# The recurrence's input of the second half in four items of one chunk, each followed by its chunk's first states

## The edit

The two items `xpB0` and `xpB1` of two chunks each become four of one chunk each, `xpB0` to `xpB3`. They go through the same two work banks. ScalarE makes the first states of a chunk right behind its eviction; before, chunk 0 was made between the evictions of the two items, and chunks 1 to 3 behind both. VectorE's setup of the start and test columns waits for the first of the items instead of the last, the low parts of chunks 0 to 2 stand ahead of the copy of `xp` into the test columns, and that of chunk 3 behind it. The load of `w2` waits for the last two of the items, as it did before.

```diff
-                ["oT3", "xpA1"], ..., ["x1T4", "xpB0", "xpB1"]]
+                ["oT3", "xpA1"], ..., ["x1T4", "xpB0", "xpB1", "xpB2", "xpB3"]]
...
                 elif name == "xp":
-                    if item.name == "xpB1":
-
-                        emptied(act, "xpB0")
-                        first_states(0)
-                    parts_of = [(w, 0, WARM, 0), (w, WARM, TT, WARM)] if item.wide else \
-                        [(2 * w + j, j * TT, TT, WARM + TT) for j in range(2)]
+                    parts_of = [(w, 0, WARM, 0), (w, WARM, TT, WARM)] if item.wide else [(w, 0, TT, WARM + TT)]
...
                     last.then_inc(work_empty[item.use % 2], 1)
+                    if not item.wide:
+
+                        emptied(act, item.name)
+                        first_states(w)
...
-            emptied(act, "xpB1")
-            for m in range(1, DC):
-                first_states(m)
             for s in range(1, STEPS):
...
-            dve.wait_ge(work_full, plan["xpB1"].use + 1)
+            dve.wait_ge(work_full, plan["xpB0"].use + 1)
...
-            state_rest(0, 0, own_cols)
-
-            emptied(dve, "xpB0")
-            emptied(dve, "xpB1")
+            for m in range(DC - 1):
+                state_rest(0, m, own_cols)
+
+            emptied(dve, "xpB2")
+            emptied(dve, "xpB3")
             copy_xp(1)
-            for m in range(1, DC):
-                state_rest(0, m, own_cols)
+            state_rest(0, DC - 1, own_cols)
...
-                if item.wide:
+                if item.wide or item.kind == "xp":
                     return product(bank[:, 0:tokens.stop - tokens.start], weight, col + item.w * P, src, tokens,
                                    waits if item.w == 0 else None)
...
-                    emptied(pe, "xpB0")
-                    emptied(pe, "xpB1")
+                    emptied(pe, "xpB2")
+                    emptied(pe, "xpB3")
```

More of the change, by code:

```diff
@@ L363, in block_kernel @@
                 ["oT0", "qB1"], ["out0"], ["x1T1", "v4"], ["x1T0"], ["oT2", "v5"], ["out2"], ["x1T2"], ["xpA0"],
-                ["oT3", "xpA1"], ["out3"], ["x1T3"], ["xpA2"], ["oT4", "xpA3", "out4"], ["x1T4", "xpB0", "xpB1"]]
+                ["oT3", "xpA1"], ["out3"], ["x1T3"], ["xpA2"], ["oT4", "xpA3", "out4"], ["x1T4", "xpB0", "xpB1", "xpB2", "xpB3"]]
         BLOCK_ORDER = (1, 0, 2, 3, 4)
@@ L497, in _ @@
                 sp.dma_start(w1_raw[:, k, :], w1[k * P:(k + 1) * P, :]).then_inc(w1_in[k], 16)
-            emptied(sp, "xpB0")
-            emptied(sp, "xpB1")
+            emptied(sp, "xpB2")
+            emptied(sp, "xpB3")
             for k in range(DC):
```

## What the kernel has to compute

```python
x = x + attention(cond_scale(x, cond_1024, weight), w_qkv, w_out)   # window of 128 tokens, 16 heads

def recurrence(x, h0, Wx, Wh, b):
    xp = jnp.einsum('ntd,dh->nth', x, Wx) + b
    def step(prev_h, xp_t):
        next_h = jnp.tanh(xp_t + prev_h @ Wh)
        return (next_h, next_h)
    _, h = jax.lax.scan(step, h0, jnp.swapaxes(xp, 0, 1))
    return jnp.swapaxes(h, 0, 1)

x = x + ffn(recurrence(x, cond_1024, Wx, Wh, b), W1, b1, W2, b2)    # 512 -> 2048 (relu) -> 512
```

## Baseline

| what | value |
|---|---|
| time, median of 3 runs | 401.57 us |
| lowest and highest of the 3 | 391.06 and 401.72 us |
| the profiled execution's own time | 391.26 us |
| its span, slowest core (core 2) | 389.5 us, mean granted clock 0.985 |
| core 3 | 386.1 us, clock 0.997 |
| shortest core (core 7) | 384.7 us |
| TensorE busy | 366.6 us, 94% of the span |
| VectorE, ScalarE busy | 247.5 us, 178.0 us |
| matmuls of the recurrence (two lines) | 137.4 and 120.3 us |

### Profiler output for the unedited kernel

One profiled execution on the slowest core, in us unless ns is written; L12 is line 12 of the kernel. 1 busy time (PEld: TensorE's weight loads), 2 busy tenths in 40 slices (PEclk: granted clock), 3 DMA queues, 4 the chain that ended last, 5 costly groups with the idle time before them and its releaser, 6 DMA issues.

```text
span 389.5 us, 6989 instructions; the slowest of 8 cores (384.7 to 389.5 us)
## 1 busy us (share of the span) xinstructions
PE 366.6 (94%) x2678; PEld 327.5 (84%) x2678; DVE 247.5 (64%) x734; ACT 178.0 (46%) x552; POOL 45.6 (12%) x56
## 2 busy tenths in 40 slices
PE   1999989999999888999999999999999999999993
PEld 1599868797778667999999999999998888888872
DVE  0675686756888522688888888888889732333222
ACT  1656546244445434466555656565665233132210
POOL 3700082122223500000000000000000500000000
PEclk9999999999999998899999999999999999999997
DMA  7982000000019501920000000000001000000003
GB/s 216 300 178 99 3 1 2 0 2 2 2 32 314 198 2 44 285 103 3 2 0 3 0 2 3 1 2 2 1 2 28 2 1 0 2 0 0 2 2 114
DMA packets 11385, 18.97 MB, mean 49 GB/s; under 512 B 3952, under 2 KB 3952, under 8 KB 10832
## 3 DMA queue, kind: packets, MB, share of 16 engines
q1 hardware_dynamic: 10464, 17.66, 15.4%
q10 hardware_dynamic: 800, 0.53, 0.5%
q0 software_dynamic: 80, 0.26, 0.3%
HBM read 17.40 MB, written 1.05 MB: 47 GB/s over the span
## 4 chain that ended last, share of the span: by engine, by line
PE 83%; DVE 6%; ACT 4%; issue 3%; DMA 2%; ACTq 0%; DVEq 0%
PE ps L1423 25%; PE ps L1217 12%; PE ps L1219 11%; PE ps L1218 11%; PE ps L1428 9%; PE ps L1354 3%; ACT probs L737 2%; DMA x_nat<-xseq 2%; PE ps L1383 2%; PE ps L1410 2%; PE ps L1318 1%; PE ps L1296 1%; PE ps L1292 1%; DVE row_max L954 1%; PE ps L1364 1%
## 5 line engine op out<-in xcount | busy, mean ns | idle before, releaser
L1423 PE MATMUL ps<-states,w_h_hi 128*128 128x276 f32 (+1 forms) x560 | 137.4, 342 | 1.6 <-DVE states L1029 1.6
L1428 PE MATMUL ps<-states,w_h_lo 128*128 128x138 f32 (+1 forms) x526 | 120.3, 229 | 0.0
L1423 PEld LDWEIGHTS ps<-states,w_h_hi 128*128 128x128 f32 x560 | 104.8, 192 | 2.0 <-issue 1.3
L1428 PEld LDWEIGHTS ps<-states,w_h_lo 128*128 128x128 f32 x526 | 102.4, 195 | 0.0
L761 ACT ACTIVATE states<-pre 128x138 fp32r<-128x138 f32 (+1 forms) x140 | 44.7, 319 | 58.3 <-DVE pre L1022 51.1
L1029 DVE TENSOR_TENSOR states<-pre,states 128x138 fp32r<-128x138 f32 (+1 forms) x144 | 42.8, 297 | 10.9 <-ACT pre L764 10.4
L1016 DVE TENSOR_TENSOR pre<-ps,xp 128x138 f32<-128x138 f32 (+1 forms) x140 | 38.7, 297 | 13.8 <-PE ps L1428 13.7
L779 ACT ACTIVATE hid_tmp<-ps,b_T 128x512 f32<-128x512 f32 x16 | 18.8, 1178 | 57.4 <-PE ps L1219 57.4
L764 ACT ACTIVATE pre<-pre 128x138 f32<-128x138 f32 (+1 forms) x140 | 42.2, 302 | 0.0
L1022 DVE TENSOR_TENSOR pre<-pre,ps 128x138 f32<-128x138 f32 (+1 forms) x140 | 40.9, 292 | 1.2
L737 ACT ACTIVATE probs<-ps,neg_max 128x128 f32<-128x128 f32 x68 | 24.0, 365 | 34.7 <-DVE neg_max L955 29.9
(11 more groups left out here) (205 smaller groups left out, 699.4 us busy)
## 6 DMA issues: line engine op xcount, KB each, us to landing
w_raw<-w SPq DMA_DIRECT2D x8, 1024.0 KB, 14.1
stage_probs<-w_cond SPq DMA_DIRECT2D x4, 256.0 KB, 7.5
stage_own<-w_qkv SPq DMA_DIRECT2D x1, 1024.0 KB, 10.5
stage_q<-w_qkv SPq DMA_DIRECT2D x1, 1024.0 KB, 12.8
stage_v<-w_qkv SPq DMA_DIRECT2D x1, 1024.0 KB, 15.2
stage_probs<-w_out SPq DMA_DIRECT2D x8, 128.0 KB, 3.5
stage_own<-w_x SPq DMA_DIRECT2D x1, 1024.0 KB, 8.1
w_h_raw<-w_h SPq DMA_DIRECT2D x1, 1024.0 KB, 7.7
```

What stands on the lines that cost most here:

```text
L1423: nc.tensor.matmul(sums[m][:, :, cols], w_h_hi[:, k, m * P:(m + 1) * P], now[:, k, :, cols], start=(taken[m] == 0 and not lo_was_first), s ...
L1428: last = nc.tensor.matmul(sums[m][:, 0, cols], w_h_lo_sb[:, k, m * P:(m + 1) * P], now[:, k, 0, cols], start=False, stop=(taken[m] == DC))
```

## Forecast, written ahead of the run

TensorE was taken to set the end where the change acts, starved twice at the handover from `xp` to step 1. From 401.57 us, 1.8 us of waits and 0.4 us of clock were taken off, giving 399.4 us, range 387 to 401.5 us.

## Timing with the edit

New time over old: 0.9895, so faster.

| | before | after |
|---|---|---|
| time, median of 6 runs | 396.41 us | 393.54 us |
| lowest and highest | 390.88 and 403.45 us | 386.80 and 401.35 us |
| the profiled execution's own time | 391.26 us | 386.80 us |
| span of the slowest core | 389.5 us (core 2) | 385.0 us (core 7) |
| spans of the cores | 384.7 to 389.5 us | 382.7 to 385.0 us |

The ratio of the times is 0.9895, with a 95% interval of 0.9872 to 0.9917: the change makes the kernel 1.05% faster, 4.1 us of 391. The timings of either kernel fall into two groups, near 391 and near 402 us before, near 387 and near 400 us after, and the ratio, the profiles and the times of the experiments are of the lower group alone.

What follows compares the result with a forecast made beforehand.

Steps and rivals of the forecast that it cites:

- The waits: Handover from `xp` to step 1: TensorE's idle 1.09 and 0.53 us go, 1.6 up to 1.9 us; 1.8 us booked.
- No new wait for chunk 3: Step 1: chunk 3 ready at 151.9 us (150.26 + 0.58 + 1.06), TensorE asks at some 152.2, so no new wait.
- That the gain lasts: Recurrence behind the handover: dense on TensorE, so the 1.8 us saved should last to the end.
- The clock, mis-sized: Behind the handover, 152 to 156 us: the waits may let TensorE's clock fall; up to 3 us could return, 0.4 taken.
- The sum: Whole kernel: 401.57 - 1.8 - 0.4 = 399.4 us.
- the chances: Whole kernel: faster by over 2% 0.05, within 2% 0.92, slower by over 2% 0.03.
- The way to the other side: Slowest core: new rhythm moves a clock fall there, 3.4 us less the 1.8 saved, so 403.2 us; no own chance given.

Runs made afterwards that it cites:

- the same waiting in one piece of 1.80 us: The changed kernel with its four items, but ScalarE makes all first states behind the last eviction; measured 390.89 and 390.90 us.

## Looking back

### Why the prediction was right in its mechanism and wrong in a size

The main cause of the measured 4.1 us is TensorE's idle time at the handover from `xp` (the recurrence's input) to the recurrence, and it is paid twice: some 2 us as waiting, and some 2 us as a lower clock behind it. With the waits left in place and only filled with useless matmuls, the kernel before takes 389.17 us instead of 391.46 on the same chip (ratio 0.9942, 0.9922 to 0.9961: 2.3 us, with 1.5 to 3.1 us within the interval); the changed kernel takes 386.8 to 387.2.

- **The waits.** The prediction said that idle times of 1.09 and 0.53 us would go and booked 1.8 us. Right: the gap ahead of step 1 shrank from 1.37 to 0.12 us between matmul starts, and the one inside step 1 from 0.93 to 0.24 us, together 1.9 us.
- **No new wait for chunk 3.** It was expected at 1.6 us behind the last item, 0.3 us ahead of TensorE's demand. No wait came, so the outcome was right, but nearly all of that margin was not there: on the changed kernel's core 7 the low part ends at 152.59 us and the pair that needs it starts at 152.67 us. The eviction was put at 0.58 us, half of what two take together; one alone takes 0.72 us.
- **That the gain lasts.** Right: the recurrence is dense on TensorE, and what follows it takes 97.6 us after and 97.8 us before.
- **The clock, mis-sized.** This is the step that failed. The prediction named the mechanism and the price, up to 3 us on the slowest core, and then took 0.4 us of it, since "one may still fall"; it gave no working for the 0.4. That term measured about 2 us. The fall was treated as bad luck that would strike one of eight cores in either kernel, but it is bound to the idle time that the change removes. The granted clock fell from 1.00 to 0.50 at this place on three of eight cores before, and on seven of eight with the same waiting in one piece of 1.80 us. It fell on none with that piece filled by twelve matmuls, on none with both waits of the kernel before filled, and on none in the changed kernel. A time is that of the slowest of eight cores, so a fall that strikes some of the eight each time is in most executions: of nine runs of before with their clocks on record, eight carried a core at a mean clock of 0.988 or less, though the mean doesn't say where it fell.
- **What could have been booked.** The profile before already had a core that kept its full clock at the handover and was slow for other reasons:

```profile
core 2: 389.5 us, clock 0.985
...
core 4: 388.0 us, clock 0.991
```

  Core 4 starts step 1 at 152.9 us and is granted 1.00 from 152 to 160 us. Without the falls at the handover it would have been the slowest, so 1.5 us of that execution were there to be had, and not 3. The 2.3 us of the filled kernel, with an interval from 1.5 us on, fit this.
- **What is left of it.** Falls at other places remain and did not come with the change. On core 1 of the changed kernel the granted clock is 0.73 from 140 to 144 us and 0.84 from 144 to 148 us; before, cores 4 and 7 fell between 140 and 152 us. On the changed kernel's slowest core the window of 72 to 80 us shows 0.79.
- **The sum.** 2.2 us were forecast and 4.1 measured, so faster and within 2%, as the chances had it, but about twice the size. The absolute time of 399.4 us was counted from a median of three timings, 401.57 us; six timings put it at 396.41, and the changed kernel at 393.54. The forecast of an absolute time carried this spread, which has nothing to do with the change. The range was said to be the three timings shifted by the effect; that gives 388.9 to 399.5 us, and not the 387 to 401.5 us stated. Two of the changed kernel's timings, 386.80 and 386.82 us, lie just under even that.
- **The way to the other side**, a fall of the clock moved onto the slowest core again, did not happen at the handover in the changed kernel, nor in the two kernels with every wait there filled.

The windows after, core 7, show the fall that is left (the granted clock is the third number from the end of a line):

```profile
72.00:80.00 8.00, 7.07 (x64) 6.37 (x65) 3.81 (x10) 4.18 (x19) 2.08 (x2) 0.79 0.01 2
144.00:152.00 8.00, 7.22 (x61) 7.04 (x59) 2.45 (x11) 5.29 (x13) 0.00 (x0) 1.00 0.01 2
152.00:160.00 8.00, 8.00 (x67) 7.95 (x66) 6.16 (x29) 4.89 (x19) 0.00 (x0) 1.00 0.67 200
```

Core 7 does in 72 to 80 us 64 matmuls where core 2 before, at 1.00, did 75. Ahead of the falls that are left TensorE was idle too. On core 1 of the changed kernel there are two pieces, and then one on core 7:

```profile
139.73 0.63 PE L1296 MATMUL ps<-ident,x_nat 128*128 128x128 f32 x4 [0.88 <-DVE x_nat L862]
141.14 0.35 PE L1223 MATMUL ps<-x1T_B_hi,w_x_hi 128*128 128x256 f32 x1 [0.78 <-ACT x1T_B_hi L675]
```

```profile
74.44 0.42 PE L1223 MATMUL ps<-cT_hi,w_qkv_hi 128*128 128x256 f32 x1 [0.93 <-ACT cT_hi L670]
```

The two pieces of core 1 add up to 1.66 us, as much as the handover had before. Other cores have the same two pieces, and between one and four of eight fall behind them in the profile of each kernel tried. No run removed or filled them, so that they cause these falls is not shown, but they are the next place to look.

### What to carry to other kernels

Where TensorE waits twice in short order ahead of a dense stretch, book the wait and, if some cores show a lower granted clock right behind it, the cost of that clock too, down to the slowest core that doesn't show it: with the slowest of eight cores as the metric, what strikes three of them in one execution is likely to strike one of them in most. A cheap test that splits the two is to fill the wait with matmuls into a bank that nobody reads. Let the consumer's first piece be made behind the producer's first piece (here that alone gave 2.8 of the 4.1 us), and split finer only for the last one.

### What the runs showed of the hardware that was not expected

- A fall of the clock came behind 1.6 to 1.8 us of idle time at this place, on three and on seven of eight cores, and in none of the profiles of six kernels with at most 0.83 us in one piece there. Between 0.83 and 1.6 us nothing was tried, and 0.83 us is no safe limit: near 74 us the clock of core 7 of the changed kernel fell behind a single idle piece of 0.93 us. The Trainium skill, in "TensorE: Matmul & The Clock Gate", section "HAM oscillation — how this bites in real kernels", tells of waits for DMA that bring the clock down again and again; the trace agrees that waits bring it down, here waits for VectorE of 1.6 to 1.8 us in all.
- The fall need not come with the wait. In the kernel before it came as the second wait ended or 0.3 us later; with the wait of 1.80 us in one piece it came between 0.1 and 1.5 us after work had begun again, when TensorE was fully busy.
- A fall cost 1.5 us on one core and 3.0 and 3.1 us on two others in the same execution of the kernel before (138.9 against 140.4 and 140.5 us, less 137.4), and 1.6 us on each of seven cores with the wait in one piece. What decides between the two lengths stays open.
